# Placing edge values on a graph kernel: row one-hots slot by slot from paired keys, and four buffer sets for two

## The diff under test

It has two parts. `by_row` is laid out tile by tile, `"p (k n) -> p k n"`, so that the 64 elements of one tile stand side by side; to compare with keys in that layout, each key is kept twice in a row (`row_pairs`, made once by a cast of 3136 elements), and the compare goes over [tile, 32, 2]. The table `rows_rep` falls away, and `iota_b` is read in its place. And there are four sets of `by_row`, `by_tile`, `values`, `value_now` and PSUM banks, not two; the added ones lie in a part of the arena that is free at that time. The loops go over four groups a turn, and every wait's offset follows.

```diff
-            by_tile = [part(21660 + u * TILES * NSB, TILES * NSB).rearrange("p (k n) -> p k n", k=TILES) for u in range(2)]
-            by_row = [part(at, TILES * CAP, BF16).rearrange("p (n k) -> p n k", k=TILES) for at in (23244, 25804)]
-            rows_rep = part(26400, TILES * CAP, BF16).rearrange("p (n k) -> p n k", k=TILES)
-            row_keys = part(26700, NG * TILES // 2, BF16).rearrange("p (g k) -> p g k", k=TILES)
+            SETS = 4
+            assert NG % SETS == 0
+            by_tile = [part(at, TILES * NSB).rearrange("p (k n) -> p k n", k=TILES) for at in (21660, 22452, 9900, 10692)]
+            by_row = [part(at, TILES * CAP, BF16).rearrange("p (k n) -> p k n", k=TILES) for at in (23244, 25804, 11484, 11740)]
+            row_pairs = part(26400, NG * TILES, BF16).rearrange("p (g k two) -> p g k two", k=TILES, two=2)
...
-                                m = nc.scalar.activation(values[u][:, k, v, :], by_row[u][:, :, k], ACT.Copy, scale=value_now[:, u, j:j + 1])
+                                m = nc.scalar.activation(values[u][:, k, v, :], by_row[u][:, k, :], ACT.Copy, scale=value_now[:, u, j:j + 1])
...
-                        nc.vector.tensor_tensor(by_row[u], rows_rep, row_keys[:, bass.ds(g, 1), :].broadcast_to([P, 2 * CAP, TILES]), ALU.is_equal).then_inc(row_hot, 1)
+                        shape = [P, TILES, CAP, 2]
+                        nc.vector.tensor_tensor(by_row[u].rearrange("p k (n two) -> p k n two", two=2),
+                                                iota_b[:, 0:2 * CAP].rearrange("p (n two) -> p n two", two=2).unsqueeze(1).broadcast_to(shape),
+                                                row_pairs[:, bass.ds(g, 1), :, :].rearrange("p a k two -> p (a k) two").unsqueeze(2).broadcast_to(shape),
+                                                ALU.is_equal).then_inc(row_hot, 1)
...
-                        nc.vector.tensor_tensor(values[u][:, 0:HALF, :, :], by_row[u][:, :, 0:HALF].rearrange("p n k -> p k n").unsqueeze(2).broadcast_to(shape),
+                        nc.vector.tensor_tensor(values[u][:, 0:HALF, :, :], by_row[u][:, 0:HALF, :].unsqueeze(2).broadcast_to(shape),
...
-                        dve.wait_ge(summed, g + 3)
-                        dve.wait_ge(placed, g + 3)
+                        dve.wait_ge(summed, g + (SETS + 1))
+                        dve.wait_ge(placed, g + (SETS + 1))
...
-                    nc.vector.tensor_copy(rows_rep, iota_b[:, 0:2 * CAP].unsqueeze(2).broadcast_to([P, 2 * CAP, TILES])).then_inc(prepared, 1)
-                    nc.vector.tensor_copy(row_keys, slot_row).then_inc(prepared, 1)
-                    dve.wait_ge(prepared, 2)
...
+                    nc.vector.tensor_copy(row_pairs, slot_row.unsqueeze(3).broadcast_to([P, NG, TILES, 2])).then_inc(prepared, 1)
+                    dve.wait_ge(prepared, 1)
...
-                    with pe.Fori(0, NG // 2) as t:
-                        for u in range(2):
-                            g = t * 2 + u
+                    with pe.Fori(0, NG // SETS) as t:
+                        for u in range(SETS):
+                            g = t * SETS + u
                             pe.wait_ge(tile_hot, g + 1)
-                            pe.wait_ge(valued, g + 3)
-                            pe.wait_ge(valued_a, g + 3)
+                            pe.wait_ge(valued, g + (SETS + 1))
+                            pe.wait_ge(valued_a, g + (SETS + 1))
                             pe.wait_ge(placed, g + 2)
```

More of the change, by code:

```diff
@@ L908, in place_slots @@
             slots = part(0, NGRP * QB4 * NSB)
-            by_tile = [part(21660 + u * TILES * NSB, TILES * NSB).rearrange("p (k n) -> p k n", k=TILES) for u in range(2)]
-            by_row = [part(at, TILES * CAP, BF16).rearrange("p (n k) -> p n k", k=TILES) for at in (23244, 25804)]
-            rows_rep = part(26400, TILES * CAP, BF16).rearrange("p (n k) -> p n k", k=TILES)
-            row_keys = part(26700, NG * TILES // 2, BF16).rearrange("p (g k) -> p g k", k=TILES)
-            value_now = part(28900, 4 * TILES).rearrange("p (u j) -> p u j", u=2)[:, :, 0:2 * HALF]
-            prepared, valued_a, value_picked, free_seen = (local(f"place_{n}") for n in ("prepared", "valued_a", "value_picked", "free_seen"))
-            values = [part(23756 + u * TILES * P, TILES * P).rearrange("p (k v n) -> p k v n", k=TILES, v=2) for u in range(2)]
+            SETS = 4
[3 more added lines that the diff above has]
+            row_pairs = part(26400, NG * TILES, BF16).rearrange("p (g k two) -> p g k two", k=TILES, two=2)
+            value_now = part(28900, SETS * TILES).rearrange("p (u j) -> p u j", u=SETS)[:, :, 0:2 * (TILES - HALF)]
+            prepared, valued_a, value_picked, free_seen = (
+                local(f"place_{n}") for n in ("prepared", "valued_a", "value_picked", "free_seen"))
+            values = [part(at, TILES * P).rearrange("p (k v n) -> p k v n", k=TILES, v=2) for at in (23756, 24780, 11996, 13020)]
             tile_hot, row_hot, valued, summed, placed = (local(f"place_{n}") for n in ("tile_hot", "row_hot", "valued", "summed", "placed"))
@@ L920, in _ @@
                 def _(act):
-                    with act.Fori(0, NG // 2) as t:
-                        for u in range(2):
-                            g = t * 2 + u
+                    with act.Fori(0, NG // SETS) as t:
+                        for u in range(SETS):
+                            g = t * SETS + u
                             act.wait_ge(summed, g + 1)
@@ L930, in _ @@
                             act.sem_inc(free_seen, 1)
-                            for j in range(2 * HALF):
+                            for j in range(2 * (TILES - HALF)):
                                 k, v = HALF + j // 2, j % 2
-                                m = nc.scalar.activation(values[u][:, k, v, :], by_row[u][:, :, k], ACT.Copy, scale=value_now[:, u, j:j + 1])
+                                m = nc.scalar.activation(values[u][:, k, v, :], by_row[u][:, k, :], ACT.Copy, scale=value_now[:, u, j:j + 1])
                             m.then_inc(valued_a, 1)
@@ L966, in _ @@
                     dve.wait_ge(placed, 1)
-                    dve.sem_inc(placed, 2)
-                    dve.sem_inc(valued, 2)
-                    dve.sem_inc(valued_a, 2)
-                    nc.vector.tensor_copy(rows_rep, iota_b[:, 0:2 * CAP].unsqueeze(2).broadcast_to([P, 2 * CAP, TILES])).then_inc(prepared, 1)
-                    nc.vector.tensor_copy(row_keys, slot_row).then_inc(prepared, 1)
-                    dve.wait_ge(prepared, 2)
[L974 to L982, removed]
+                    dve.sem_inc(placed, SETS)
+                    dve.sem_inc(valued, SETS)
+                    dve.sem_inc(valued_a, SETS)
+                    nc.vector.tensor_copy(row_pairs, slot_row.unsqueeze(3).broadcast_to([P, NG, TILES, 2])).then_inc(prepared, 1)
+                    dve.wait_ge(prepared, 1)
+                    for u in range(SETS):
                         make_rows(u, u)
@@ L985, in _ @@
                         make_tiles(u, u)
[L986 to L990, removed]
+                    with dve.Fori(0, NG // SETS - 1) as t:
+                        for u in range(SETS):
+                            g = t * SETS + u
+                            make_rows(g + SETS, u)
+                            add_slots(g, u)
+                            make_values(g + SETS, u)
+                            make_tiles(g + SETS, u)
+                    for u in range(SETS):
+                        add_slots(NG - SETS + u, u)
                 @block.tensor
                 def _(pe):
-                    pe.sem_inc(summed, 2)
-                    with pe.Fori(0, NG // 2) as t:
-                        for u in range(2):
-                            g = t * 2 + u
+                    pe.sem_inc(summed, SETS)
+                    with pe.Fori(0, NG // SETS) as t:
+                        for u in range(SETS):
+                            g = t * SETS + u
                             pe.wait_ge(tile_hot, g + 1)
-                            pe.wait_ge(valued, g + 3)
-                            pe.wait_ge(valued_a, g + 3)
+                            pe.wait_ge(valued, g + (SETS + 1))
+                            pe.wait_ge(valued_a, g + (SETS + 1))
                             pe.wait_ge(placed, g + 2)
```

## The computation

```python
def step(f, _):
    msg = f[src] * edge_weight[:, None]
    agg = jax.ops.segment_sum(msg, dst, num_segments=n)
    f = (1.0 - ALPHA) * agg + ALPHA * feat_0
    return (f, None)
out, _ = jax.lax.scan(step, feat, None, length=K)      # K = 10
...
x = _layernorm(x + _L0_gnn_ref(x, edge_weight, src, dst), axis=-1)
x = _layernorm(x + _L1_gnn_ref(x, edge_index, edge_attr_16, ...), axis=-1)   # an MLP on every edge
x = _layernorm(x + _L2_gnn_ref(x, src, dst, L2_gnn_W, L2_gnn_b), axis=-1)
x = _layernorm(x + _L3_gnn_ref(x, edge_index, ...), axis=-1)
```

## Baseline

| | |
|---|---|
| median of three runs | 8641.18 us |
| lowest and highest run | 8636.84, 8651.21 us |
| the profiled execution, first to last instruction | 8640.6 us |
| PE, DVE, ACT busy over the whole span | 87%, 76%, 47% |
| the loops of placing | about 626.8 to 1181.2 us |

### One profiled run, no edit

The page is one execution under the profiler, slowest core; times in us unless marked ns, Lnnn a source line. Parts: engine busy times, 40 slices in busy tenths (PEclk is TensorE's granted clock), DMA queues, the critical chain, the costliest instruction groups (busy, mean ns, idle before and its releaser), DMA issues. The chain is left out here.

```text
span 8640.6 us, 563982 instructions
## 1 busy us (share of the span) xinstructions
PE 7490.3 (87%) x228719; PEld 6386.0 (74%) x228719; DVE 6536.9 (76%) x13039; ACT 4071.0 (47%) x9117; POOL 5548.3 (64%) x5894
## 2 busy tenths in 40 slices
PE   4967758889999999999999999499999899949794
PEld 4856648889999999999999999344444454449794
DVE  5779979978888898888888888544444444478787
ACT  1229969944444444444444444244444444424242
POOL 2520000068888888888888888477777777738384
PEclk7559975589999999999999999799999999979797
DMA  5210026689999999999999999433333333249495
GB/s 80 92 47 0 0 69 246 247 299 342 338 338 339 340 340 336 340 340 338 340 340 338 339 338 339 122 77 79 78 79 79 79 79 77 64 161 339 161 338 166
DMA packets 833483, 1832.18 MB, mean 212 GB/s; under 512 B 245310, under 2 KB 306774, under 8 KB 831838
## 3 DMA queue, kind: packets, MB, share of 16 engines
q1 hardware_dynamic: 752974, 1777.08, 58.4%
q0 software_dynamic: 59776, 46.03, 4.8%
q10 hardware_dynamic: 20624, 7.81, 0.5%
HBM read 1667.67 MB, written 157.79 MB: 211 GB/s over the span
## 5 line engine op out<-in xcount | busy, mean ns | idle before, releaser
L1491 PE MATMUL banks<-arena 128*128 128x48 bf16 x58800 | 2352.6, 184 | 5.4 <-issue 5.4
L1491 PEld LDWEIGHTS banks<-arena 128*128 128x128 fp8e4 x58800 | 2270.5, 95 | 5.9 <-issue 5.7
L1457 DVE TENSOR_TENSOR banks<-banks,wslot 128x384 f32<-128x384 f32 (+1 forms) x3600 | 1984.5, 569 | 343.8 <-PE banks L1491 309.8
L1391 POOL TENSOR_TENSOR arena<-arena 128x768 bf16<-128x768 f32 (+2 forms) x1200 | 1838.3, 1540 | 422.6 <-DVE arena L1461 414.1
L1323 ACT CAST arena<-banks 128x384 bf16<-128x384 f32 (+1 forms) x2400 | 1178.8, 493 | 1872.6 <-DVE banks L1457 1693.7
L1491 PE MATMUL banks<-xc,arena 128*128 128x48 bf16 x24500 | 1943.0, 184 | 62.0 <-DVEq L1470 14.9
L1491 PEld LDWEIGHTS banks<-xc,arena 128*128 128x128 fp8e4 x24500 | 1864.4, 95 | 164.5 <-issue 104.7
L1773 POOL DMA_INDIRECT f<-node_table,idx x1568 | 1554.2, 991 | 557.6 <-issue 466.9
L1461 DVE TENSOR_TENSOR arena<-banks,arena 128x384 f32<-128x384 f32 (+1 forms) x2400 | 1350.4, 574 | 95.4 <-ACT arena L1323 2.3
L1505 PE MATMUL banks<-arena 32*128 32x144 bf16 x80400 | 1374.8, 222 | 21.5 <-issue 13.3
L1505 PEld LDWEIGHTS banks<-arena 32*128 32x128 bf16 x80400 | 1261.2, 93 | 49.2 <-issue 17.8
(11 more groups left out here) (385 smaller groups left out, 13650.6 us busy)
## 6 DMA issues: line engine op xcount, KB each, us to landing
arena<-onehots SPq DMA_DIRECT2D x1200, 512.0 KB, 4.9
arena<-onehots SPq DMA_DIRECT2D x1500, 256.0 KB, 5.2
arena<-onehots SPq DMA_DIRECT2D x300, 576.0 KB, 5.8
arena<-onehots SPq DMA_DIRECT2D x300, 544.0 KB, 5.3
arena<-in_dst SPq DMA_DIRECT2D x195, 512.0 KB
arena<-onehots SPq DMA_DIRECT2D x300, 288.0 KB
onehots<-arena SPq DMA_DIRECT2D x100, 768.0 KB, 3.2
arena<-key_rows SPq DMA_DIRECT2D x196, 196.0 KB
```

What stands on the lines that cost most here:

```text
L1391: nc.gpsimd.tensor_tensor(mp_low[b], mp_rest[b], mp_mid[b], ALU.subtract).then_inc(lo_done[b], 1)
L1457: nc.vector.tensor_tensor(bank, bank, w, ALU.mult).then_inc(m_done, 1)
L1491: m = nc.tensor.matmul(to, g_ring[b][:, i * P:(i + 1) * P], x_part, start=c == 0, stop=c == 2)
```

## Measured

Faster: a run takes 1.1% less time than it did.

The changed kernel took 8541.76 us, median of four runs (8536.57 to 8551.38), beside 8640.23 us for the kernel before (8636.84 to 8651.21): a ratio of 0.9885, 95% interval 0.9871 to 0.9899. The forecast was 8544.

The account below looks back on a forecast made before the run. ACT was taken to bound placing at 2.81 us a group, falling to 2.31. 97 us from ACT's steps plus 1.4 from the start, less 1.2 for the cast, took 8640.6 to 8543.6, forecast 8544 us; range 8528 to 8626.

Parts of the forecast that it names:

- The bound: Placing loop: ACT never waits and sets 2.81 us a group; DVE free of waits needs 2.45, PE 2.00 to 2.02.
- The price of an element: ACT's activations in placing: wide-step reads cost 1.8 ns an element against 0.83; side by side, 0.302 us becomes 0.240.
- three rows: Placing's ACT activations, DVE's L947 and DVE's L652: widely spaced reads, each at 1.8 ns an element.
- The compare by pairs: DVE's make_rows in placing stays at 0.42 us with paired keys; bounds 0.42 and 1.08, middle value 0.69.
- Four sets: Placing's buffers: worth nothing today beyond 1.4 us at the start, but needed once ACT is 0.50 us a group faster.
- The 0.46 us to spare: Two sets, old pace: PE's matmuls end at 712.50, ACT's copy that waits for them starts at 712.96.
- The start: Start of placing, PE at 1.2 GHz: ACT's third copy waits 1.38 us for PE; four sets save 1.4 us.
- The cast: Ahead of the loop: cast of 3136 elements takes 2.6 us (1.8 to 3.4), replaces 1.35 us of copies, adds 1.2.
- DVE as the bound: Rival, placing: make_rows at 1.08 us gives 8625, or make_values keeping 1070 ns gives 8570; chance 0.15.
- ACT unchanged: Rival, placing: the 62 ns belong to scale operand or fp32 output, ACT keeps 2.81 us, time 8641; chance 0.13.
- The slow pair compare: Rival, DVE's make_rows: both inputs pay 1.8 ns an element, 2.00 us, 165 us added, 8806; chance 0.05.
- PE's clock: Rival, placing: PE, busier at 87%, is granted 1.2 GHz, 3.6 us a group, up to 160 us more; chance 0.02.

Follow-up runs that it names:

- copy_ahead: Changed kernel with ACT's copy to value_now issued one group ahead, before the eight activations of the group before: 8498.11 us, 0.9833 of the kernel before.
- dve_pad: Changed kernel with one unused memset of 440 elements at the end of each of DVE's 192 loop turns: 8575.01 us, 0.9921 of the kernel before.
- old_layout: Changed kernel with the old by_row layout, rows_rep and eight keys, but four sets: 8639.89 us, 0.9995 of the kernel before.
- The probe: Changed kernel with a block of test instructions at various steps ahead of placing: eight ACT activations took 2.02 us at steps up to 8 bytes, 2.48 at 16.

## Review

### Why the prediction was right

- **The bound.** It read ACT as the engine that never waits, with DVE at 2.45 and PE at 2.02 below its 2.81. For the changed kernel two runs show it: taking 0.25 us a group off ACT alone gives 45 us (copy_ahead), and a pad on DVE costs only what passes ACT's 2.31 (dve_pad). For the kernel before it rests on the trace, in which ACT waits for nobody once the loop runs, and on old_layout, in which more buffers leave the 2.81 as it is.
- **The price of an element.** The step was from 0.302 to 0.240 us for an activation, by three rows with 1.8 ns an element. The page of a profile has no column for spacing; it came out of durations that were too long for their size. Measured: 1.93 / 8 = 0.241 us. The probe, with nothing else running, has 2.02 and 2.48 us for eight, where placing has 2.02 and 2.51. `make_values` was put at 687 ns and took 693. One of the three rows behind the price was weaker than it was taken for: L652 has its output as far apart as its inputs, so it could not tell a cost of the read from one of the write; L974 of the probe does, on ACT.
- **The compare by pairs.** Taken at 0.42, measured 0.419. This was the term with the least behind it. Its middle value, 0.69, was what single keys cost (685 ns), and the statement that it would hardly move the sum held.
- **Four sets.** Said to be worth nothing at ACT's old pace and to be needed at the new one: 0 and 26 us. The 0.46 us to spare was too large, as it left out the 0.21 us from PE's end to the copy: with two sets it was 0.25, half of what ACT gained. The sum has no such term, so this cost nothing; it would have mispriced a change without the sets.
- **The terms of the sum.** The steps were put at 97.2 us and gave (2.805 - 2.315) x 196 = 96.1. The start was put at 1.4 us and gave 1.85, as ACT had waited at its fourth copy too. The cast took 1.79 us, its lower bound, and not 2.6, so the preparing work grew by 0.44 us and not by 1.2.
- **The sum.** 96.1 + 1.85 - 0.44 = 97.5, which is what placing shows, beside 97 forecast. The mechanism was right; that the sum came to within 1 us is partly luck, since one error of 1.1 us and two that add to 1.2 went opposite ways. The last 1.8 us of the span's 99.3 lie in other stages, and runs of one kernel differ by more.
- **The rivals.** DVE as the bound exists, and starts 0.24 us further; `make_values` did not keep its 1070 ns, so the twofold reading of each row was not its cost. ACT unchanged falls with the activations at 334 ns and with the probe. The slow pair compare falls with `make_rows` at 419 ns. PE's clock stayed at 1.00 with PE 87% busy.

What stays open: whether the price of a lone access is the same while PE and another engine read at full pace. The mean durations in placing and in the probe are 334 and 334 ns side by side, and 397 and 392 ns by eight, so it can't be far off.

### What to carry to other kernels

When an instruction's duration is too long for its element count, set it against one of the same engine with elements side by side before looking for a wait; a layout that saves one cheap compare can make nine reads behind it dearer. Cost the buffers at the new pace, not the old one: four sets were worth nothing until the engine was faster. And when the bounding engine is only 0.24 us a turn behind the next, look for the other idle piece of the bounding engine first: moving one copy gave 45 us more.

### What the runs showed of the hardware that was not expected

- The price of spacing fits the share of accesses that are alone in a 16-byte line: 0, 0.5, 0.75 and 1 of 0.9 ns at steps of up to 8, of 12, of 14 and of 16 bytes or more on ACT. DVE pays 0.7 ns at 16 bytes and nothing at 8. On ACT a wide step of the output costs next to nothing (2.08 us against 2.02 for eight).
- An activation starts 0.14 us after a copy of 8 elements if it doesn't use it, and 0.39 us after if it does.
- A DVE memset begins 0.04 us after the end of a compare ahead of it, where a compare in its place begins 0.08 to 0.09 us before that end.
